# Routing folded into the combination stage, rows kept in one scratch by expert, expert tiles unrolled, results scattered straight to the output

## The chip, the cores and the metric

The kernel runs on one core of a Trainium2 chip. The metric is device microseconds (us) of one execution. The engines are PE (TensorE: PE the matmuls, PEld their weight loads), DVE (VectorE), ACT (ScalarE), POOL (GpSimd) and SP (SyncE, which here only issues DMAs). Each engine works through its own queue in order; semaphores tie the queues together.

## The reference, cut to what matters

```python
x = q                                                  # [2, 2048, 256] f32: N = 4096 rows
x = x + attention(layernorm(x), Wq, Wk, Wv, Wo, bq, bk, bv, bo, rel_table)   # 16 heads of 16
x = x + ffn(layernorm(x), w1, b1, w2, b2, wr, br)

def ffn(x):                                            # x: [4096, 256]
    logits = x @ wr + br                               # 8 experts
    top_p, top_i = top_k(softmax(logits), 2)
    gate = top_p[:, 0] / (top_p[:, 0] + top_p[:, 1])
    out = 0
    for e in range(8):
        h = gelu(x @ w1[e] + b1[e])                    # 256 -> 1024, exact gelu
        out += where(top_i[:, 0] == e, (h @ w2[e] + b2[e]) * gate[:, None], 0)
    return out
```

Each row uses only its best expert; the second best enters the gate alone.

## The kernel before

Six functions run one after the other, each in a block of its own with a barrier of all engines at its end: `project` (queries, keys and values into HBM), `attend` (32 head-batches of 16 key tiles; leaves the turned context in the scratch `ct`), `combine`, `route`, `experts`, `gather`.

In `attend`, POOL first fills parts of the scratch with zeros: band columns, and with five DMAs the whole of `xs` (L557 to L558); behind these it writes the identity with which PE turns things. SP's queue holds the stage's loads and stores, head-batch by head-batch.

`combine` (L831) has 16 rounds of 2 x 128 rows. SP loads x and the turned context of a round (four DMAs into `c_ct`). POOL adds the output bias to x (L902). PE multiplies the context by Wo (L942, 8 matmuls into `c_po`). DVE adds the two (L971: the residual sum, `x1`), takes statistics (L974, L978); ACT takes the root (L920); DVE the reciprocal (L990) and the normal rows (L994, `c_xn`). PE turns these (L950), ACT copies the turned rows out (L927), PE multiplies them by the router's weights (L958), and DVE adds the router's bias two rounds later (L986). In each round ACT and DVE also split one of the 16 weight halves (w1 or w2 of an expert, 1 MB from HBM into `c_raw`) into two float16 parts: ACT the high one (L923), DVE the low one (L982). SP stores both `x1` and `xn` to HBM. The constants (Wo, bo, wr, br) are loaded at the stage's start.

`route` (L999) takes the logits of all rows at once: best, second, one-hot, rank within the expert (two matmuls with a triangle and with ones, then scans, L1102), the expert's start (L1103), the slot of each row, the expert that owns each tile of 128 slots, the gate. An expert's slots are padded to whole tiles, so there are 39 tiles at most, 40 with the pair's. SP reads all of `xn` back (4 MB), POOL scatters it in 32 indirect DMAs of 128 rows to the slots (L1046), and waits for them.

`experts` (L1121) is a loop over 20 pairs of tiles: SP loads a tile of slots (L1168, `e_xs`); PE turns it (L1204); ACT and DVE split it into two float16 parts (L1255, L1279); PE takes the first layer in 48 small matmuls (L1215), ACT Gelu with its bias (L1266), DVE splits the result (L1288, L1290), PE takes the second layer in 24 matmuls (L1226), DVE scales and adds the bias (L1297), SP stores `y`. Which expert's weights a tile uses, each engine reads from `owner` with a register load (on PE L1230, two at the head of a pair). POOL has nothing to do. PE's order within a pair is: first layer of both, turns of the next two, second layer of both.

`gather` (L1307): POOL gathers y by slot in 32 indirect DMAs (L1323), DVE multiplies by the gate and adds `x1` (L1332), SP stores the output in four parts.

Of the kernel before, what the change touches and what calls it, by code (L numbers as in the profile page):

```python
# [13 lines left out]
ds = bass.ds  # L14
# [47 lines left out]
SLOTS = (SLOT_TILES + 1) * P  # L62
# [259 lines left out]
def scratch(nc):  # L322

    def dram(name, shape, dt):
        return nc.dram_tensor(name, shape, dt, kind="Internal").ap()

    return {
        "q": dram("q_stack", [H, PR, N], fp16),
        "k": dram("k_stack", [H, PR, N], fp16),
        "terms": dram("q_terms", [2, 2 * ST, 3, P], fp16),  # L330
        "rel": dram("rel_stack", [PR, RW], fp16),
        "band": dram("band_rows", [2, S, BW], fp32),
        "num": dram("ctx_sums", [B, E, S], fp32),
        "den": dram("ctx_weights", [BH, S], fp32),
        "inv": dram("ctx_inverses", [BH, S], fp32),
        "ct": dram("ctx_turned", [B, E, S], fp32),
        "x1": dram("x_attended", [N, E], fp32),
        "xn": dram("x_normal", [N, E], fp32),
        "xs": dram("x_slots", [SLOTS, E], fp32),
        "y": dram("y_slots", [SLOTS, E], fp32),  # L340
    }

def attend(nc, hbm, v_all):

    with ExitStack() as ctx:
# [31 lines left out]
        ident_done, const_done, rel_in, zeros_done, zeros_stored, slots_zero = (  # L378
            sem(f"a_{n}") for n in ("ident_done", "const_done", "rel_in", "zeros_done", "zeros_stored", "slots_zero"))
# [30 lines left out]
        with nc.Block() as block:  # L410

            @block.sync
            def _(sp):
# [94 lines left out]
                for n in range(BH):  # L508
# [41 lines left out]
            def _(pool):  # L550
# [6 lines left out]
                for t in range(0, SLOTS, 8 * P):  # L557
                    pool.dma_start(hbm["xs"][t:t + 8 * P].rearrange("(p t) e -> p (t e)", p=P), zeros[:]).then_inc(slots_zero, 16)  # L558
# [54 lines left out]
                pool.wait_ge(slots_zero, 16 * (SLOTS // (8 * P)))  # L613
# [214 lines left out]
WS = 64.0  # L828

def combine(nc, io, hbm, w1, w2, logits):  # L831

    with ExitStack() as ctx:
# [3 lines left out]
        wo, wr = sb("c_wo", [P, 2, E]), sb("c_wr", [P, 2, NE])  # L838
        bo, br, eps = sb("c_bo", [P, E]), sb("c_br", [P, NE]), sb("c_eps", [P, 1])
        raw = [sb(f"c_raw{i}", [P, 2 * FI]) for i in range(2)]  # L840

        x, ct = sb("c_x", [P, 2, B, E]), sb("c_ct", [P, 2, B, 2, P])
        xb, x1, xn = sb("c_xb", [P, 2, B, E]), sb("c_x1", [P, 2, B, E]), sb("c_xn", [P, 2, B, E])
        stats, mv, sd, rs = sb("c_stats", [P, B, 6]), sb("c_mv", [P, B, 2]), sb("c_sd", [P, B]), sb("c_rs", [P, B])
        xnt = sb("c_xnt", [P, 2, B, 2, P])
        ps = lambda n, s: ctx.enter_context(nc.psum_tensor(n, s, fp32))
# [3 lines left out]
        ident_done, consts_in, eps_done = sem("c_ident_done"), sem("c_consts_in"), sem("c_eps_done")  # L850
        raw_in, hi_done, lo_done = [sem(f"c_raw_in{i}") for i in range(2)], sem("c_hi_done"), sem("c_lo_done")
        x_in, ct_in, stored = ([sem(f"c_{n}{k}") for k in range(2)] for n in ("x_in", "ct_in", "stored"))
        xb_done, o_done, x1_done, stats_done, mv_done, sd_done, rs_done, xn_done, turned, xnt_done, lp_done, l_done, tick = (
            sem(f"c_{n}") for n in ("xb", "o", "x1", "stats", "mv", "sd", "rs", "xn", "turned", "xnt", "lp", "l", "tick"))

        x_h = io["L0_attn_q"].rearrange("b (t p) e -> p t b e", p=P)
        rows = lambda name: hbm[name].rearrange("(b t p) e -> p t b e", p=P, b=B)
        ct_h = hbm["ct"].rearrange("b (m p) s -> p b m s", p=P)

        with nc.Block() as block:  # L860

            @block.sync
            def _(sp):
                sp.dma_start(wo[:], io["L0_attn_Wo"].rearrange("(c p) n -> p c n", p=P)).then_inc(consts_in, 16)
                sp.dma_start(bo[:], io["L0_attn_bo"].rearrange("(a n) -> a n", a=1).to_broadcast([P, E])).then_inc(consts_in, 16)

                def load(i):
                    k = i % 2
                    sem_wait(sp, xb_done, i - 1)
                    sp.dma_start(x[:, k], x_h[:, i]).then_inc(x_in[k], 16)  # L870
                    sem_wait(sp, o_done, i - 1)
                    for b in range(B):
                        sp.dma_start(ct[:, k, b], ct_h[:, b, :, i * P:(i + 1) * P]).then_inc(ct_in[k], 16)

                def store(i):
                    k = i % 2
                    sp.wait_ge(x1_done, i + 1)
                    sp.dma_start(rows("x1")[:, i], x1[:, k]).then_inc(stored[k], 16)
                    sp.wait_ge(xn_done, B * i + B)
                    sp.dma_start(rows("xn")[:, i], xn[:, k]).then_inc(stored[k], 16)  # L880
# [3 lines left out]
                sp.dma_start(wr[:], io["L0_ffn_wr"].rearrange("(c p) n -> p c n", p=P)).then_inc(consts_in, 16)  # L884
                sp.dma_start(br[:], io["L0_ffn_br"].rearrange("(a n) -> a n", a=1).to_broadcast([P, NE])).then_inc(consts_in, 16)
                for i in range(ST):
                    if i + 2 < ST:
                        load(i + 2)
                    store(i)
                for k in range(2):  # L890
                    sp.wait_ge(stored[k], 16 * ST)

            @block.gpsimd
            def _(pool):
                make_ident(pool, ident, ident_done)
                pool.wait_ge(consts_in, 64)
                for i in range(ST):
                    k = i % 2
                    pool.wait_ge(x_in[k], 16 * (i // 2) + 16)
                    sem_wait(pool, x1_done, i - 1)  # L900
                    for b in range(B):
                        mm = pool.tensor_tensor(xb[:, k, b], x[:, k, b], bo[:], ALU.add)  # L902
                        if b == B - 1:
                            mm.then_inc(xb_done, 1)

            @block.scalar
            def _(act):
                def load(e):
                    for k in range(2):
                        sem_wait(act, lo_done, 2 * e - 1 + k)  # L910
                        act.dma_start(raw[k][:].rearrange("p (c n) -> p c n", c=(2, 8)[k]),
                                      io[("L0_ffn_w1", "L0_ffn_w2")[k]][e].rearrange("(c p) n -> p c n", p=P)).then_inc(raw_in[k], 16)

                load(0)
                act.wait_ge(eps_done, 1)
                for i in range(ST + 1):
                    if i < ST:
                        act.wait_ge(mv_done, B * i + B)
                        sem_wait(act, rs_done, i)
                        act.activation(sd[:], mv[:, :, 1], ACT.Sqrt, bias=eps[:]).then_inc(sd_done, 1)  # L920
                        e, k = i // 2, i % 2
                        act.wait_ge(raw_in[k], 16 * e + 16)
                        act.activation((w1, w2)[k][0][:, e], raw[k][:], ACT.Copy, scale=WS).then_inc(hi_done, 1)  # L923
# [4 lines left out]
                    if i % 2 == 1 and i + 1 < ST:  # L928
                        load(i // 2 + 1)

            @block.tensor
            def _(pe):
                pe.wait_ge(ident_done, 2)
                pe.wait_ge(consts_in, 64)
                for i in range(ST + 2):
                    if i < ST:
# [6 lines left out]
                        mm.then_inc(o_done, 1)  # L943
                    if 1 <= i <= ST:
# [7 lines left out]
                    if i >= 2:  # L952
# [6 lines left out]
                        mm.then_inc(lp_done, 1)  # L959

            @block.vector
            def _(dve):
                dve.memset(eps[:], EPS).then_inc(eps_done, 1)
                dve.wait_ge(consts_in, 64)
                for i in range(ST + 2):
                    k = i % 2
                    if i < ST:
                        dve.wait_ge(o_done, i + 1)
                        dve.wait_ge(xb_done, i + 1)
                        sem_wait(dve, stored[k], 32 * (i // 2))  # L970
                        dve.tensor_tensor(x1[:, k], po[k][:], xb[:, k], ALU.add).then_inc(x1_done, 1)  # L971
                        dve.wait_ge(x1_done, i + 1)
                        for b in range(B):
                            dve.bn_stats(stats[:, b], x1[:, k, b]).then_inc(stats_done, 1)  # L974
                        sem_wait(dve, sd_done, i)
                        wait_apart(dve, stats_done, B * i + B, tick)
                        for b in range(B):
                            dve.bn_aggr(mv[:, b], stats[:, b]).then_inc(mv_done, 1)  # L978
                        e, kw = i // 2, i % 2
                        hi, lo = (w1, w2)[kw]  # L980
                        dve.wait_ge(hi_done, i + 1)
                        dve.scalar_tensor_tensor(out=lo[:, e], in0=raw[kw][:], scalar=WS, in1=hi[:, e], op0=ALU.mult, op1=ALU.subtract)\  # L982
                           .then_inc(lo_done, 1)
                    if i >= 2:
# [392 lines left out]
```

## Time and profile before

| | |
|---|---|
| median of 3 runs | 2235.93 us (2235.86 to 2238.06) |
| profiled execution, its own time | 2236.37 us |
| its span in the trace | 2234.5 us |
| busy, share of the span | PE 86%, DVE 71%, ACT 66%, POOL 55% |
| mean granted clock of TensorE | 0.92 |

The profile is of one execution. Its span runs from the first to the last traced event, and its own time has 1.87 us more. The busy share of the span is a mean over stages with different limits, so the views by stage are what is read below.

### The profile page before, as it was taken

To read this page: it belongs to the slowest core of one execution; us is meant where nothing else is said; L and a number is where in the kernel's file an instruction comes from. 1 tells how busy PE (TensorE), PEld (TensorE's weight loads), DVE (VectorE), ACT (ScalarE), POOL (GpSimd) and SP (SyncE) were. 2 spreads that over 40 slices of the span, in tenths; PEclk is the share of its full clock that TensorE was granted. 3 is DMA by queue.
4 is the path that set the end of the run, shared out by engine and by line. 5 is a ranking of instruction groups with operands and counts; after the bars stand their busy time and mean duration, and the time that the engine had idled before them with its cause. 6 is when DMAs were issued, how large, how long until landed. Compare 5 with 4: busy or idle time off the path is not lost. (4 is left out here: it accounts for less than half of the span.)

```text
span 2234.5 us, 42825 instructions
## 1 busy us (share of the span) xinstructions
PE 1930.8 (86%) x14195; PEld 841.2 (38%) x14196; DVE 1589.8 (71%) x2795; ACT 1481.1 (66%) x3059; POOL 1235.5 (55%) x1586
## 2 busy tenths in 40 slices
PE   6868999999999999999999999999955623999990
PEld 3521333333333333333333333333324423777770
DVE  3468899999999999999999999999106631333332
ACT  2212898999899989998999899989833311333330
POOL 3256677777777777777777777777202333000005
PEclk9965999999999999999999999999976656999995
DMA  4476676677667766777677667775427842111107
GB/s 111 150 213 222 159 197 190 186 199 189 196 187 195 196 193 187 193 197 194 187 190 194 198 186 189 198 196 174 125 81 232 255 159 81 34 32 38 38 26 228
DMA packets 341854, 368.41 MB, mean 165 GB/s; under 512 B 35168, under 2 KB 314160, under 8 KB 340912
## 3 DMA queue, kind: packets, MB, share of 16 engines
q1 hardware_dynamic: 326112, 331.56, 53.2%
q0 software_dynamic: 5072, 17.88, 2.5%
q10 hardware_dynamic: 10496, 16.78, 2.4%
q8 instruction: 94, 1.54, 0.3%
q14 instruction: 80, 0.66, 0.1%
HBM read 203.82 MB, written 153.92 MB: 160 GB/s over the span
## 5 line engine op out<-in xcount | busy, mean ns | idle before, releaser
L776 DVE TENSOR_REDUCE a_top<-a_m 128x1 f32<-128x512 f32 x2048 | 1272.7, 681 | 114.7 <-PE a_m L637 103.7
L761 ACT ACTIVATE a_p<-a_sc 128x512 f32<-128x512 f32 x2048 | 1109.8, 605 | 135.1 <-PE a_sc L658 54.7
L637 PE MATMUL a_m<-a_mk,a_mq 48*128 48x512 f16 x2048 | 724.9, 394 | 18.6 <-DVE a_top L776 18.5
L676 PE MATMUL a_o<-a_p,a_v 128*32 128x512 f32 x4096 | 546.5, 606 | 0.7 <-ACT a_p L761 0.7
L658 PE MATMUL a_sc<-a_ql,a_kk 51*128 51x512 f16 (+3 forms) x1280 | 414.1, 350 | 0.8 <-ACT a_p L761 0.5
L564 POOL TENSOR_SCALAR a_over<-a_diff 128x512 f32<-128x512 f32 (+2 forms) x384 | 365.0, 950 | 33.6
L658 PE MATMUL a_sc<-a_qr,a_kk 51*128 51x512 f16 (+3 forms) x1152 | 337.5, 346 | 0.2
L747 ACT ACTIVATE a_stage<-a_r 128x384 f32<-128x384 f32 x512 | 251.5, 491 | 81.0 <-PE a_r L630 64.7
L666 PE MATMUL a_sc<-a_ident,a_band 128*128 128x128 f32 x1472 | 273.7, 293 | 0.0
L637 PEld LDWEIGHTS a_m<-a_mk,a_mq 48*128 48x128 f16 x2048 | 191.6, 94 | 143.9 <-DVE a_top L776 87.3
L658 PEld LDWEIGHTS a_sc<-a_ql,a_kk 51*128 51x128 f16 x1280 | 116.9, 93 | 296.2 <-ACT a_p L761 232.7
L666 PEld LDWEIGHTS a_sc<-a_ident,a_band 128*128 128x128 f32 x1472 | 152.0, 141 | 186.3 <-issue 186.3
L1266 ACT ACTIVATE e_g<-e_ph,e_b 128x128 f32<-128x128 f32 x320 | 91.0, 369 | 189.2 <-PE e_ph L1215 189.2
L1323 POOL DMA_INDIRECT g_y<-y_slots,slot x32 | 33.5, 1046 | 321.2 <-PEq L1318 311.8
L630 PE MATMUL a_r<-a_rel,a_mq 48*128 48x384 f16 x512 | 171.6, 335 | 25.2 <-POOL a_ident L90 14.9
L658 PEld LDWEIGHTS a_sc<-a_qr,a_kk 51*128 51x128 f16 x1152 | 93.1, 94 | 265.0 <-ACT a_p L761 219.1
L566 POOL TENSOR_TENSOR a_fold<-a_over,a_stage 128x512 f32<-128x512 f32 x128 | 162.6, 1270 | 10.7
L562 POOL TENSOR_TENSOR a_diff<-a_stage 128x512 f32<-128x512 f32 x128 | 163.1, 1274 | 0.1
L562 POOL TENSOR_TENSOR a_diff<-a_fold 128x256 f32<-128x256 f32 (+1 forms) x256 | 151.2, 590 | 20.1
L1288 DVE CAST e_gh<-e_g 128x1024 f16<-128x1024 f32 x40 | 27.8, 694 | 152.3 <-ACT e_g L1266 152.3
L587 POOL TENSOR_TENSOR a_acc<-a_stage 128x4 f32<-128x4 f32 x128 | 26.3, 206 | 197.9 <-issue 172.2
L676 PEld LDWEIGHTS a_o<-a_p,a_v 128*32 128x32 f32 x4096 | 80.8, 108 | 116.8 <-issue 115.8
(163 smaller groups left out, 1997.6 us busy)
## 6 DMA issues: line engine op xcount, KB each, us to landing
band_rows<-a_stage SPq DMA_DIRECT2D x128, 764.0 KB, 4.7
a_band<-band_rows SPq DMA_DIRECT2D x128, 512.0 KB, 4.6
a_band<-band_rows SPq DMA_DIRECT2D x128, 256.0 KB, 5.6
c_raw<-in_L_ffn_w ACTq DMA_DIRECT2D x16, 1024.0 KB, 9.2
a_mq<-q_stack SPq DMA_DIRECT2D x64, 192.0 KB, 5.3
a_kk<-k_stack SPq DMA_DIRECT2D x64, 192.0 KB, 3.9
a_v<-v_all SPq DMA_DIRECT2D x32, 256.0 KB, 4.5
a_mk<-k_stack SPq DMA_DIRECT2D x64, 96.0 KB, 5.4
```

The costliest lines, as they stand in the source:

```text
L562: pool.tensor_tensor(diff[:, :, 0:w], a, b, ALU.subtract).then_inc(tree, 1)
L564: pool.tensor_scalar(over[:, :, 0:w], diff[:, :, 0:w], 0.0, None, ALU.max).then_inc(tree, 1)
L566: pool.tensor_tensor(to, over[:, :, 0:w], b, ALU.add).then_inc(tree, 1)
L630: pe.matmul(rb[:, 0:RW], mq[at, k, t * P:(t + 1) * P], rel[at], start=True, stop=True).then_inc(rel_out, 1)
L637: pe.matmul(ring[(4 * T + x) % 3][:], mq[at, k, t * P:(t + 1) * P], mk[at, k, c0:c0 + 4 * P], start=True, stop=True).then_inc(to_take, 1)
L658: mm = pe.matmul(to[:, (i0 - lo) * P:(i1 - lo) * P], kk[at, k, j * P:(j + 1) * P], q[at, k, c0:c0 + (i1 - i0) * P], start=i0 == lo, stop=T ...
L666: mm = pe.matmul(sc[(4 * (ST * n + j) + x) % 3][:, (i - 4 * bank) * P:(i - 4 * bank + 1) * P], band[:, i, c0:c0 + P], ident[:], start=Fals ...
L676: mm = pe.matmul(o[VC * g:VC * g + VC, :], v[:, k, j], pb[:, s % 2, 4 * P * g:4 * P * (g + 1)], start=j == 0, stop=True, skip_group_check= ...
L747: act.activation(stage[:, y % 2, t], rb[:, 0:RW], ACT.Copy).then_inc(evac, 1)
L761: act.activation(pb[:, s % 2, 4 * P * bank:4 * P * (bank + 1)], sc[u % 3][:], ACT.Exp, scale=SOFT).then_inc(exps, 1)
L776: dve.tensor_reduce(top[:, k, t, quarter_:quarter_ + 1], ring[(4 * T + x) % 3][:], AX.X, ALU.max).then_inc(taken, 1)
L1266: act.activation(g[:, k, n], ph[k][:, n], ACT.Gelu, bias=b1[:, ds(e[k] * IC + n, 1)], scale=1.0 / WS)\
```

## The change

`route` and `gather` go; `combine` and `experts` take their work.

*Rows.* The scratches `x1`, `xn`, `xs` and `y` become one, `xs`, of rows of 260 words: the 256 of the residual sum x1, then its mean, reciprocal deviation, gap between best and second logit, and the row's number. Each expert has room for N + 128 rows in it, so a row's place needs no knowledge of the other experts' counts: it is the expert's next free row. The zero-fill of `xs` goes; eight DMAs fill 128 rows behind each expert's last with rows whose number is N.

*First loads.* Nine loads (Wo, bo, wr, br, b1 and the first four tiles of x) are issued on SP inside `attend`, in the last head-batch but one.

*The combination.* Scoring, choosing and placing run in the same rounds, skewed: in DVE's round i stand the sum of i, the normalisation of i-1, the logits of i-3, and then by turns the choice for a group of two rounds or its placing. DVE's sum writes straight into a ring of GR = 3 groups of rows; an even round waits until the group three earlier has been scattered. PE's rounds hold the products of i, the ranking of a group (14 small matmuls, odd rounds), the turns of i-1, the logits of i-2. POOL adds biases two rounds ahead, writes the row numbers and scatters a group in four indirect DMAs. Only experts 0 to 3 are split here, a half every two rounds.

*The experts.* The loop over pairs becomes 39 tiles written out. SP loads 128 rows of 260 words from the tile's first row (a register load each) into a ring of 8. POOL normalises tile t+5 and then scatters the finished rows of tile t-2 to the output by row number (numbers of N and above are dropped). PE's order is register load, first layer of t, turns of t+2, second layer of t-2. ACT takes a Tanh per tile for the gate, 0.5 (1 + tanh(gap / 2)); DVE adds bias, multiplies by the gate and adds x1 in two operations. Experts 4 to 7 are loaded by SP and split in tiles 0, 2, 4 and 5.

The core of the diff (new parts of the order; the unchanged arithmetic is cut):

```diff
 def attend(...):
...
+                    if n == BH - 2:
+                        load_next(sp)
...
-                for t in range(0, SLOTS, 8 * P):
-                    pool.dma_start(hbm["xs"][t:t + 8 * P].rearrange("(p t) e -> p (t e)", p=P), zeros[:]).then_inc(slots_zero, 16)
                 make_ident(pool, ident, ident_done)
...
+EARLY = 4
+XR, GR = 4, 3
...
 def combine(...):            # SP
+                sp.wait_ge(tail_done, 1)
+                for e in range(NE):
+                    t = sp.value_load(tail[0:1, e:e + 1], min_val=e * ROOM, max_val=e * ROOM + N)
+                    sp.dma_start(hbm["xs"][ds(t, P)], fill[:]).then_inc(filled, 16)
+                sp.wait_ge(filled, 16 * (NE + 1))
...
+                def send(r):                                     # POOL
+                    k = r % GR
+                    pool.wait_ge(slot_done, r + 1)
+                    pool.wait_ge(gap_done, r + 1)
+                    pool.wait_ge(named, r + 1)
+                    for q in range(4):
+                        pool.indirect_dma_start(out=hbm["xs"], out_offset=bass.IndirectOffsetOnAxis(ap=slot[:, k, q:q + 1], axis=0),
+                                                in_=row[:, k, q], in_offset=None, bounds_check=SPARE - 1, oob_is_err=True).then_inc(sent[k], 16)
+                for r in range(GROUPS + 2):
+                    for i in (2 * r + 2, 2 * r + 3):
+                        if i < ST:
+                            bias(i)
+                    if r < GROUPS:
+                        name(r)
+                    if r >= 2:
+                        send(r - 2)
...
+                    if i >= 5 and i % 2 == 1:                    # PE, behind the products of i
+                        rank((i - 5) // 2)
...
+                def attended(i):                                 # DVE
+                    k, to = i % 2, mine(i)
+                    dve.wait_ge(o_done, i + 1)
+                    dve.wait_ge(xb_done, i + 1)
+                    if i % 2 == 0:
+                        sem_wait(dve, sent[i // 2 % GR], 64 * (i // 2 // GR))
+                    dve.tensor_tensor(to[:, :, 0:E], po[k][:], x[:, i % XR], ALU.add).then_inc(x1_done, 1)
...
                 for i in range(ST + 2):
                     if i < ST:
+                        attended(i)
+                    if 1 <= i <= ST:
+                        normal(i - 1)
+                    if i >= 3:
+                        scored(i - 3)
+                    if i >= 4 and i % 2 == 0:
+                        choose(i // 2 - 2)
+                    if i >= 5 and i % 2 == 1:
+                        place((i - 5) // 2)
+                    if i < ST and i % 2 == 1:
+                        low(i)
+                scored(ST - 1)
+                choose(GROUPS - 1)
+                place(GROUPS - 1)
...
 def experts(...):
+        RING, AHEAD = 8, 5
...
+                for t in range(T):                               # SP
...
+                    if t >= RING - 2 and EARLY + t - RING + 3 < NE:
+                        load_weights(EARLY + t - RING + 3)
+                    first = sp.value_load(first_row[0:1, t:t + 1], min_val=0, max_val=SPARE)
+                    sem_wait(sp, stored[k], 16 * (t // RING))
+                    sp.dma_start(row[:, k], hbm["xs"][ds(first, P)]).then_inc(row_in[k], 16)
...
+                for t in range(AHEAD):                           # POOL
+                    normal(t)
+                for t in range(T + 2):
+                    if t + AHEAD < T:
+                        normal(t + AHEAD)
+                    if t >= 2:
+                        store(t - 2)
...
+                for t in range(T + 2):                           # PE
+                    if t < T:
+                        e = pe.value_load(owner[0:1, t:t + 1], min_val=0, max_val=NE - 1)
+                        first[t] = up(t, e)
+                    if t + 2 < T:
+                        turn(t + 2)
+                    if t >= 2:
+                        down(t - 2, first.pop(t - 2))
...
+                    act.activation(bend[:, t % 4:t % 4 + 1], row[:, t % RING, GAP:GAP + 1], ACT.Tanh, scale=0.5).then_inc(bend_done, 1)
```

## Rows read from the trace of the kernel before

**Rows 1.** Windows by stage: stretch, length, PE, PEld, DVE, ACT, POOL, clock, DMA, GB/s.
```profile
1674.12:1787.31 113.19, 68.95 (x260) 54.28 (x259) 72.08 (x138) 37.45 (x42) 34.22 (x28) 0.67 0.78 241
1787.31:1808.46 21.15, 13.18 (x52) 11.74 (x52) 9.99 (x23) 5.87 (x7) 0.00 (x0) 0.50 0.43 140
1808.46:1869.27 60.81, 0.58 (x2) 0.14 (x2) 10.15 (x37) 1.51 (x2) 33.53 (x38) 0.50 0.40 138
...
1877.82:2177.40 299.58, 274.12 (x2956) 235.29 (x2956) 104.28 (x158) 102.64 (x359) 0.00 (x0) 0.99 0.10 34
2177.40:2234.50 57.10, 0.05 (x1) 0.00 (x0) 13.45 (x33) 0.00 (x0) 33.46 (x32) 0.54 0.69 223
```

**Rows 2.** Timeline of attention's start: start us, busy us, operation, [idle before, releaser].
```profile
144.61 5.47 DVE L776 TENSOR_REDUCE a_top<-a_m 128x1 f32<-128x512 f32 x9 [1.80 <-PE a_m L637]
```

**Rows 3.** Timeline of the combination's start, DVE.
```profile
1674.12 0.69 DVE L971 TENSOR_TENSOR c_x<-c_po,c_xb 128x512 f32<-128x512 f32 x1 [17.97 <-PE c_po L942]
```

**Rows 4.** Instructions by tile, of the turned context `c_ct`: its loads' landing.
```profile
DMA to landing us min/median/max: 2.2/6.0/9.9
```

**Rows 5.** Timeline of one round (low clock), then two of PE at full clock.
```profile
1690.10 0.68 DVE L971 TENSOR_TENSOR c_x<-c_po,c_xb 128x512 f32<-128x512 f32 x1
...
1690.24 1.12 PE L950 MATMUL c_pn<-c_ident,c_xn 128*128 128x128 f32 x4 [3.27 <-DVE c_xn L994]
...
1691.70 0.25 DVE L978 BATCH_NORM_AGGREGATE c_mv<-c_stats 128x2 f32<-128x6 f32 x2
...
1692.71 3.76 PE L942 MATMUL c_po<-c_wo,c_ct 128*128 128x256 f32 x8
...
1697.77 0.73 DVE L994 TENSOR_SCALAR c_xn<-c_x,c_mv,c_rs 128x256 f32<-128x256 f32 x2
...
1738.43 0.66 PE L950 MATMUL c_pn<-c_ident,c_xn 128*128 128x128 f32 x4 [1.32 <-DVE c_xn L994]
...
1739.74 1.97 PE L942 MATMUL c_po<-c_wo,c_ct 128*128 128x256 f32 x8
```

**Rows 6.** Timeline of routing, DVE: one of its small operations.
```profile
1816.58 0.17 DVE L1103 TENSOR_TENSOR r_start<-r_end,r_room 128x8 f32<-128x8 f32 x1
```

**Rows 7.** Instructions by line, L1046: ns min/median/max, first and last start.
```profile
L1046 POOLq MOVE  x32: 29/29/29, 1823.1 to 1848.1; - x32
L1046 POOL DMA_INDIRECT x_slots<-r_xn,slot x32: 969/973/1131, 1824.0 to 1863.7; - x32
```

**Rows 8.** The same line's DMAs.
```profile
DMA to landing us min/median/max: 2.4/2.4/2.6
```

**Rows 9.** Instructions by line, L1023: POOL's drain at routing's end.
```profile
L1023 POOLq DRAIN  x1: 2668/2668/2668, 1866.4 to 1866.4; - x1
```

**Rows 10.** Timeline of PE over one pair of expert tiles.
```profile
2013.44 0.33 PE L1215 MATMUL e_ph<-e_xh,w1h 128*128 128x128 f16 x2 [1.03 <-issue]
...
2021.68 0.27 PE L1226 MATMUL e_py<-w2h,e_gh 128*128 x1
...
2028.47 0.34 PE L1215 MATMUL e_ph<-e_xh,w1h 128*128 128x128 f16 x2 [1.03 <-issue]
```

**Rows 11.** Instructions by line, L1230: PE's register load per tile.
```profile
L1230 PEldq TENSOR_LOAD <-owner x40: 299/301/492, 1876.0 to 2162.5; - x40
```

**Rows 12.** Instructions by line, L1168: the tiles' loads.
```profile
DMA to landing us min/median/max: 2.0/2.1/4.9
```

**Rows 13.** Groups by line and shape, POOL: an operation of one row tile's size.
```profile
L564 POOL TENSOR_SCALAR a_over<-a_diff 128x256 f32<-128x256 f32 x128 | 108.0, 844 | 11.2
```

**Rows 14.** Instructions by tile, `c_xb`: POOL's bias sums.
```profile
L902 POOL TENSOR_TENSOR c_xb<-c_x,c_bo x32: 721/726/2775, 1670.3 to 1784.2; 128x256 f32<-128x256 f32 x32
```

**Rows 15.** The page's DMA issues: KB each, median us to landing.
```profile
c_raw<-in_L_ffn_w ACTq DMA_DIRECT2D x16, 1024.0 KB, 9.2
```

**Rows 16.** Timeline of ACT, the combination's first table load.
```profile
1676.07 1.28 ACT L920 ACT_TABLE_LOAD   x1 [31.45 <-DVE c_mv L978]
1677.37 0.29 ACT L920 ACTIVATE c_sd<-c_mv,c_eps 128x2 f32<-128x2 f32 x1
```

More of the change, by code:

```diff
@@ L882, in _ @@
                 load(0)
                 load(1)
[L884 to L891, printed above, removed]
+                sp.wait_ge(fill_done, 2)
@@ L896, in _, with bias @@
[L896 to L904, printed above, removed]
+                def bias(i):
+                    pool.wait_ge(x_in[i % XR], 16 * (i // XR) + 16)
+                    for b in range(B):
+                        mm = pool.tensor_tensor(x[:, i % XR, b], x[:, i % XR, b], bo[:], ALU.add)
+                    mm.then_inc(xb_done, 1)
@@ L916, in _ @@
+                load(0, 0)
+                load(0, 1)
+                act.wait_ge(b1_turned, 1)
+                act.activation(b1[:], pb1[:], ACT.Copy).then_inc(b1_done, 1)
                 for i in range(ST + 1):
@@ new lines, in normal @@
+                def normal(i):
+                    k, to = i % 2, mine(i)
+                    dve.wait_ge(sd_done, i + 1)
+                    dve.reciprocal(to[:, :, RSTD], sd[:, k]).then_inc(rs_done, 1)
+                    dve.wait_ge(rs_done, i + 1)
+                    sem_wait(dve, turned, i - 1)
+                    for b in range(B):
+                        dve.tensor_scalar(xn[:, k, b], to[:, b, 0:E], to[:, b, MEAN:MEAN + 1], to[:, b, RSTD:RSTD + 1],
+                                          ALU.subtract, ALU.mult).then_inc(xn_done, 1)
@@ L1114, in _ @@
-                then(dve.tensor_copy(owner[:], ownf[:]))
-                dve.wait_ge(ex_done, 1)
-                then(dve.tensor_scalar(ex[:], ex[:], 1.0, None, ALU.add))
-                then(dve.reciprocal(gate[:], ex[:]))
-def experts(nc, io, hbm, w1, w2, owner):
+                then(dve.tensor_tensor_scan(end[:], ione[:], room[:], 0.0, ALU.mult, ALU.add))
+                then(dve.tensor_tensor(past[:], starts_at[:], each(end[:], SLOT_TILES), ALU.is_ge))
+                then(dve.tensor_reduce(ownf[:], past[:], AX.X, ALU.add))
@@ new lines, in _ @@
+                then(dve.tensor_scalar(own7[:], ownf[:], float(NE - 1), None, ALU.min))
+                dve.tensor_copy(owner[:], own7[:]).then_inc(tables, 1)
+                then(dve.tensor_tensor(past[:], past[:], each(room[:], SLOT_TILES), ALU.mult))
+                then(dve.tensor_reduce(skip[:], past[:], AX.X, ALU.add))
+                then(dve.tensor_tensor(skip[:], starts_at[:, :, 0], skip[:], ALU.subtract))
+                then(dve.scalar_tensor_tensor(out=rowf[:], in0=ownf[:], scalar=float(ROOM), in1=skip[:], op0=ALU.mult, op1=ALU.add))
@@ L1240, in _ @@
-                for k in range(2):
-                    turn(0, k)
-                tile_pairs(pe, tiles)
+                for t in range(2):
+                    turn(t)
+                first = {}
+                for t in range(T + 2):
[6 more added lines that the diff above has]
+                        down(t - 2, first.pop(t - 2))
@@ L1252, in high @@
+                def high(t):
                     act.wait_ge(xt_done, t + 1)
                     sem_wait(act, h_done, 2 * (t - 1))
[L1255 to L1269 removed]
@@ L1271, in _, with middle @@
-                for k in range(2):
-                    high(0, k)
-                tile_pairs(act, tiles)
+                    act.activation(xh[:, t % 2], px[t % 2][:], ACT.Copy).then_inc(xh_done, 1)
+                def middle(t):
+                    k = t % 2
+                    e = act.value_load(owner[0:1, t:t + 1], min_val=0, max_val=NE - 1)
+                    sem_wait(act, gl_done, t - 1)
+                    for n in range(IC):
+                        if n % HC == 0:
+                            act.wait_ge(h_done, 2 * t + n // HC + 1)
+                        act.activation(g[:, k, n], ph[k][:, n], ACT.Gelu, bias=b1[:, ds(e * IC + n, 1)], scale=1.0 / WS).then_inc(g_done, 1)
@@ new lines, in _ @@
+                act.activation(warm[:], b1[:, 0:1], ACT.Gelu)
+                for t in range(2):
+                    high(t)
+                for t in range(T):
+                    if t in split_at:
+                        high_weights(split_at[t])
+                    middle(t)
+                    act.wait_ge(row_in[t % RING], 16 * (t // RING + 1))
+                    sem_wait(act, gate_done, t - 3)
+                    act.activation(bend[:, t % 4:t % 4 + 1], row[:, t % RING, GAP:GAP + 1], ACT.Tanh, scale=0.5).then_inc(bend_done, 1)
+                    if t + 2 < T:
+                        high(t + 2)
@@ L1344, in build @@
+                for t in range(2):
+                    low(t)
+                for t in range(T + 2):
+                    if t in split_at:
+                        low_weights(split_at[t])
+                    if t < T:
+                        split(t)
+                    if t + 2 < T:
+                        low(t + 2)
+                    if t >= 2:
+                        finish(t - 2)
 def build(nc, io, out):
```

566 lines of the change are left out of this document (257 added, 309 removed).

## The prediction, made before the result was known

> **What bounds the kernel now.** I read the stages first [rows 1]; a stretch's columns are the engines' busy time, then the granted clock of TensorE as a share of 2.4 GHz. Attention ends at 1656.0 us and the change hardly touches it. The 578 us behind it are a chain of stages with a barrier between each two: the combination, 113.2 us from its first residual sum to the one of round 14; 21.2 us more to its barrier; 60.8 us of routing, in which PE is busy 0.58 us and POOL 33.5; 299.6 us of experts, PE busy for 274; and 57.1 us of gathering, with no matmul at all. So two stretches are POOL's issue of 32 indirect DMAs each, and only in the experts is PE the bound. In one round of the combination [rows 5] the next residual sum (L971) starts right behind the normalisation (L994), 8.32 us after the one before: DVE, ACT and the weights' split take turns. In the experts [rows 10] two first-layer products and two turns run from 2013.44 to 2021.68, two second-layer products to 2027.43, and then PE stands for 1.03 us ("issue") until 2028.47: 15.03 us for a pair of tiles.
>
> **The change, part by part.** A(i) is the start of round i's residual sum, and the sum is against the profiled span of 2234.5 us.
>
> Attention: five zero-fills leave POOL's queue ahead of the identity that PE waits for. DVE stood 1.80 us for the first product [rows 2], and its own fills end about then, so at most 1.8 is won; I take -1.7, between 0 and -1.8. The nine early loads sit on SP in the last head but one, where SP waits for scores anyway: nothing, up to 2 if band rows queue behind them.
>
> Filling the combination: DVE waited 17.97 us for its first sum [rows 3], to 1674.12, behind constants. Now only the turned context has to land: second issue at 0.45, landing 2.2 us at best (median 6.0) [rows 4], then eight matmuls at the low clock, 3.76 [rows 5]. 6.5 instead of 18.1: -11.6 (between -12 and -7.8).
>
> The rounds. DVE's part of one is the sum with statistics, 1690.10 to 1691.95 = 1.85, plus the normalisation of the round before, about 1.05 with its reciprocal [rows 5]. New is the order: PE's products for round i+1 now stand in its queue behind the turn of round i-1, which waits for this round's normalisation. That chain (turn, logits, product) is 1690.24 to 1696.47 = 6.24 at 1.2 GHz and 1738.43 to 1741.71 = 3.28 at 2.4 [rows 5], so a round is 2.9 + 0.25 + 6.24 = 9.4 or 6.4; half of each gives 7.9. DVE's new ranking fits in the shadow: choosing is ten small operations per two rounds and placing is five, at some 0.21 apiece (0.17 [rows 6] and the step to the next), and only one weight half is split per two rounds.
>
> What does not fit is the buffer of rows. Three groups of two rounds exist; the sum of an even round 2r, r >= 3, waits until group r-3 has been scattered, and that group is placed only in round 2r-1, the one directly ahead. DVE's queue is in order, so the normalisation behind this sum, and through it PE, waits as well. From the place, a scatter costs POOL's start 0.87 (estimate: the step from POOL's first address move at 1823.1 to the first scatter at 1824.0), three pitches of 1.27, and 2.4 from last issue to landing [rows 7, 8]: 7.1. Two rounds are then 2.9 + 6.5 (after such a stall PE has stood for some 5 us, so the low clock) + 2.9 + 0.2 + 1.0 (place) + 7.2 = 20.7, against 16.2 now (2 x 113.2/14). With A(1) at 3.5, A(2) 8.0 later (no logits yet), three rounds of 7.9, 11.3 to A(6) and four double rounds, A(0) to A(14) takes 3.5 + 8.0 + 23.7 + 11.3 + 82.8 = 129.3 against 113.2: **+16**. Bounds: the fast chain in every even round gives 17.7 a pair, a scatter 2 us later gives 23: -15 to +10 on this term.
>
> The end of the combination. From A(14): 9.4 to A(15), 6.5 of round 15, then choosing and placing of the last two groups with PE's ranking between, 10.7: 26.6 to the last place. Routing's slots stood 32.1 after A(14): -5.5. Behind it: before, 49.9 to the experts' barrier. Now four scatters 7.1, POOL's drain 2.7 [rows 9], barrier 0.6: 10.4; SP's eight tail fills run beside them (load of a register 0.30 [rows 11], assertion and issue 0.6, eight times, plus 2 to land: 9.4). **-39.5** (-33 to -41).
>
> The experts' start: 8.6 before, 1869.27 to 1877.82 [rows 1]. Now register and row load 2.7 [rows 12], normalisation 0.84 [rows 13], turn, split: 5.8: -2.8.
>
> The tiles. Per tile I take half of the two first-layer products and turns, 8.24/2 = 4.12, and 2.62 for the second layer (24 matmuls at 0.109; the second of a pair waited some 0.25 for DVE, which has two tiles' time now): 6.74. The register load, 0.30 with about 0.2 of checks [rows 11], falls either behind the second layer, during which PE's sequencer gets ahead, or on the path: 6.7 to 7.25. I take 6.85, since the second layer leaves it the time. DVE's 104.3/40 = 2.6 and ACT's 102.6/40 = 2.6 us per tile [rows 1] leave room for the gate (three small operations) and for experts 4 to 7, whose halves arrive while tiles run; a pair of 1 MB loads needs 9.2 us to land [rows 15] and each waits for the split before, so I add 4 (0 to 15) where tile 7 waits for expert 7, and 2 for the first tile at the low clock. 39 x 6.85 + 6 = 273 against 299.6: **-26.5** (-39 to -5).
>
> The end: 57.1 us of gathering go. Left: gate and residual on DVE 1.1, a scatter 0.9 + 2.4, drain 2.7: 7.4, so **-49.7**; here the price is well known.
>
> Sum: -1.7 - 11.6 + 16.1 - 5.5 - 39.5 - 2.8 - 26.5 - 49.7 = -121.2, a span of 2113.3. The profiled run took 2236.37, 1.87 above its span and 0.4 above the median of 2235.93: 2115.2, so **2115 us**.
>
> **The rivals.** (a) *POOL's ring sets the experts' pace.* POOL normalises tile t+5 and then stores tile t-2; the row of t+5 is loaded only when t-3, stored just before, has landed. Start 0.3 + landing 2.4 + SP 0.13 + row 2.1 [rows 12] + normalisation 0.84 [rows 13] = 5.8, or 6.4 with a start of 0.87: under 6.85, but not by much. A POOL operation of this size has taken 0.73 and 2.78 [rows 14], the latter beside DVE's weight split; at that price the ring is 7.8 and 34 tiles cost 0.95 each: 2147. For it: the margin is 1 us. Against: DVE is busy 40% of the time at most.
>
> (b) *The same ring, at the worst of every row, makes it slower than before.* Start 0.87, landing 2.6, row 4.9 (its longest, with other loads about), operation 2.78: 11.3 a tile, 34 x 4.45 = 151 more: 2266. It decides from 10.4 a tile, where the 121 are used up. Against: the long rows need traffic, and in the experts the DMA engines are 10% busy [rows 1].
>
> (c) *The scatter is early enough.* If the wait in even rounds costs nothing beyond the round's own chain, nine rounds at 7.9 replace 11.3 + 82.8: 23 less, 2092. Against: the wait and the place are one round apart in the code; for: nothing in this trace has scatters beside DVE work.
>
> (d) *The gate's Tanh evicts Gelu's table.* A table load is 1.28 us, and the next activation starts 0.02 behind it [rows 16]. No row has Tanh. Two loads per tile make ACT 2.6 + 0.3 + 2.6 = 5.5: still under PE's 6.85, and no loss. By that ACT would take 2.9 + 5.3 = 8.2 a tile and the time would be 39 x 1.35 = 53 more, 2168. The row that shows the drain hidden speaks against this price.
>
> (e) *It does not do what it says:* the stages' waits come back in full elsewhere, as a stall of 3 us in each tile. No row shows such a stall.
>
> **How the numbers follow.** The forecast 0.62, with its own range of 2090 to 2135; (a) 0.18; (c) 0.10; (d) 0.05; (b) 0.03; (e) 0.02. The range for 8 in 10 leaves out the lower end of (c), (b), (d)'s upper part and (a) beyond 8 us: 2082 to 2165. A difference counts from 0.2%, 4.5 us: faster 0.95, same 0.02, slower 0.03.
>
> **What would show it.** The timeline after: the first residual sum 6 to 7 us behind attention's end; even rounds from the sixth on in which DVE stands some 5 to 7 us, released by the rows' scatter, and double rounds of about 20 us; a combination that is longer round by round though half the weight work has left it; no stretch with POOL alone; first-layer matmuls in the experts at a period of 6.7 to 7.2 us without PE's gap of 1 us; one ACT_TABLE_LOAD for Gelu, or two per tile by (d); a last scatter and drain within 8 us of the last matmul. Wrong it would be if the tile period is above 7.5 (the ring, then POOL waits for rows), if DVE does not stand in even rounds, or if attention itself moves by more than 3 us.

## The result, and the profile after

The changed kernel took 2117.72 us (median of 4 runs, 2113.36 to 2124.46) against 2236.99: a ratio of 0.947, 95% interval 0.944 to 0.950. The forecast was 2115. A second batch of the same kernel gave 2118.46. In the first batch the runs before lie within 3 us and those after within 11; in the later batches the kernel before spreads over 3 to 9 us (7 to 9 runs) and the changed one over 14 (4 runs). The spread is taken up below.

Windows by stage of the profiled run after (columns as in [rows 1]): filling, rounds up to A(14), last place, barrier, the experts' start, first tiles, the other tiles, end.

```profile
1647.69:1654.31 6.62, 4.24 (x10) 3.31 (x11) 0.06 (x2) 1.64 (x3) 6.32 (x18) 0.50 0.70 202
1654.31:1791.72 137.41, 81.84 (x330) 66.56 (x329) 62.32 (x197) 24.50 (x34) 46.56 (x55) 0.56 0.41 126
1791.72:1815.31 23.59, 14.45 (x94) 13.19 (x94) 15.96 (x67) 4.18 (x6) 7.65 (x8) 0.50 0.39 116
1815.31:1827.00 11.69, 0.00 (x0) 0.00 (x0) 4.40 (x19) 0.00 (x0) 5.43 (x6) 0.50 0.51 175
1827.00:1834.03 7.03, 1.35 (x5) 0.58 (x5) 0.42 (x1) 2.24 (x5) 2.94 (x4) 0.50 0.57 194
1834.03:1884.00 49.97, 48.27 (x532) 42.82 (x533) 38.06 (x43) 34.91 (x89) 19.56 (x11) 0.95 0.48 156
1884.00:2116.50 232.50, 217.55 (x2352) 187.78 (x2350) 102.20 (x196) 82.47 (x309) 88.26 (x64) 1.00 0.12 35
2116.50:2122.70 6.20, 0.00 (x0) 0.00 (x0) 0.91 (x2) 0.00 (x0) 0.98 (x1) 0.73 0.01 1
```

Against [rows 1], the two stretches with PE idle, 60.81 and 57.10 us, are gone; what is left of them is 11.69 and 6.20. The combination's rounds are longer, 137.4 us for 113.2. Two rounds of it, in the timeline of DVE:

```profile
1734.25 0.69 DVE L1080 TENSOR_TENSOR c_row<-c_po,x_tiles 128x512 f32<-128x512 f32 x1 [3.96 <-PE c_po L1038]
...
1737.69 0.17 DVE L1122 CAST c_slot<-c_slotf 128x4 uint32<-128x4 f32 x1
1737.77 2.28 DVE L1127 SCALAR_TENSOR_TENSOR w1l<-raw,w1h 128x2048 f16<-128x2048 f32 x1
1747.64 0.69 DVE L1080 TENSOR_TENSOR c_row<-c_po,x_tiles 128x512 f32<-128x512 f32 x1 [7.59 <-DMA x_rows<-c_row,c_slot]
...
1756.56 0.69 DVE L1080 TENSOR_TENSOR c_row<-c_po,x_tiles 128x512 f32<-128x512 f32 x1 [4.39 <-PE c_po L1038]
```

The even round's sum stands 7.59 us and is released by the rows' scatter; the odd one 4.39, released by PE. POOL in the same stretch:

```profile
1738.67 2.26 POOL L965 DMA_INDIRECT x_rows<-c_row,c_slot  x1 [11.42 <-DVE c_slot L1122]
1741.24 0.99 POOL L965 DMA_INDIRECT x_rows<-c_row,c_slot  x1 [0.31 <-issue]
1742.54 0.98 POOL L965 DMA_INDIRECT x_rows<-c_row,c_slot  x1 [0.30 <-issue]
1743.83 0.98 POOL L965 DMA_INDIRECT x_rows<-c_row,c_slot  x1 [0.30 <-issue]
```

By steps, in us against the profiled run before; the second column of traces is the changed kernel run again, unedited:

| step | forecast | first trace | second trace |
|---|---|---|---|
| attention's end | -1.7 | -8.4 | -5.3 |
| filling | -11.6 | -11.4 | -11.5 |
| A(0) to A(14) | +16.1 | +24.2 | +23.6 |
| to the last place | -5.5 | -8.5 | -8.6 |
| to the experts' first matmul | -42.3 | -39.7 | -39.5 |
| tiles | -26.5 | -17.1 | -27.8 |
| end | -49.7 | -50.9 | -50.9 |
| sum | -121.2 | -111.8 | -120.0 |

### The profile page after: what moved, and what is told of

It is laid out like the page before. It is cut to its first block and busy times, and to the rows that moved or that the text cites. A ratio compares the mean times of both kernels' runs of the same rounds, so it can differ in the third digit from the quotient of the medians.

```text
span 2122.7 us, 42654 instructions
## 1 busy us (share of the span) xinstructions
PE 1937.1 (91%) x14231; PEld 849.6 (40%) x14231; DVE 1603.8 (76%) x2929; ACT 1482.4 (70%) x3088; POOL 1305.8 (62%) x1639
## 5 line engine op out<-in xcount | busy, mean ns | idle before, releaser
L1322 ACT ACTIVATE e_g<-e_ph,b 128x128 f32<-128x128 f32 x312 | 88.6, 370 | 142.5 <-PE e_ph L1276 131.9
L625 PE MATMUL a_r<-a_rel,a_mq 48*128 48x384 f16 x512 | 171.7, 335 | 16.7 <-POOL a_ident L89 12.4
L1237 POOL TENSOR_SCALAR x_tiles<-e_row 128x256 f32<-128x256 f32 x39 | 69.7, 1788 | 156.1 <-DMA e_row<-x_rows 151.3
L1371 DVE SCALAR_TENSOR_TENSOR first_wo<-e_py,e_b 128x256 f32<-128x256 f32 x39 | 16.6, 425 | 123.3 <-DMA out<-first_wo,e_row 122.2
```

Source lines behind the costliest of these rows:

```text
L625: pe.matmul(rb[:, 0:RW], mq[at, k, t * P:(t + 1) * P], rel[at], start=True, stop=True).then_inc(rel_out, 1)
L1237: pool.tensor_scalar(xs[:, t % XS], row[:, k, 0:E], row[:, k, MEAN:MEAN + 1], row[:, k, RSTD:RSTD + 1], ALU.subtract, ALU.mult).then_inc(x ...
```

## The experiments

**Attention.** The kernel before with its fills late:

```diff
-                for t in range(0, SLOTS, 8 * P):
-                    pool.dma_start(hbm["xs"][t:t + 8 * P]..., zeros[:])
...
+                    if 8 <= n < 8 + SLOTS // (8 * P):      # behind head-batch n
+                        t = (n - 8) * 8 * P
+                        pool.dma_start(hbm["xs"][t:t + 8 * P]..., zeros[:])
```

> The kernel before, with its five 1 MB zero-fills issued one each in head-batches 8 to 12 instead of ahead of everything. Theory T1 (the fills' bytes delay the first band rows: ACT stood 12.92 us for a band store in the trace of before, 6.98 in that of after): first products 1.9 us earlier and that wait about 6 us shorter, 7 to 9 us in all, so 2228 to 2230. Rival (only their place in POOL's queue costs): 1.9 us, 2235.

2228.79 against 2237.28, 0.9965 (0.9952 to 0.9978): 5 to 11 us, so the fills' place in POOL's queue (1.9) isn't all. And the kernel before once more:

> The kernel before once more, unedited, for a second trace of attention, whose end came at 1656.0 us in the first one and at 1647.7 to 1655 in the traces with the zero-fill gone or late. Theory T1 (the fill costs some 4 us in the traces, and what more the times say is not in attention): 1655 to 1658. Rival (attention's end varies by itself as much): below 1653.

Its attention ended at 1660.5, later than either expectation. The wait of ACT for the first band store (attention's rows, on their way through the scratch), in the timelines of the two traces before, of late_fill and of the changed kernel:

```profile
174.07 0.49 ACT L747 ACTIVATE a_stage<-a_r 128x384 f32<-128x384 f32 x1 [12.92 <-DMA band_rows<-a_stage]
```
```profile
177.11 0.49 ACT L747 ACTIVATE a_stage<-a_r 128x384 f32<-128x384 f32 x1 [16.31 <-DMA band_rows<-a_stage]
```
```profile
168.45 0.49 ACT L748 ACTIVATE a_stage<-a_r 128x384 f32<-128x384 f32 x1 [9.94 <-DMA band_rows<-a_stage]
```
```profile
164.70 0.49 ACT L742 ACTIVATE a_stage<-a_r 128x384 f32<-128x384 f32 x1 [6.98 <-DMA band_rows<-a_stage]
```

With the fills ahead, 12.9 and 16.3; in the 12 traces without them there, 7.0 to 11.3. The store itself takes 22.7 and 26.1 us from issue to landing with them, 16.7 to 21.1 without. Attention ends at 1656 and 1660 with them, at 1647.7 to 1655.1 without. So T1's mechanism holds: 5 MB of zeros on the DMA queues held up the first band rows. Its size is less sure: the wait is 3.0 and 6.4 us shorter in late_fill where 6 was said, and late_fill's trace also has 109.5 us from A(0) to A(14) against 113.2 and 112.2 before, where no fill is involved. The 7 to 11 us that are left of the wait were not pursued; POOL's four fills of band columns, which stay, land 1.5 to 1.7 us ahead of that store in late_fill and in both traces of the changed kernel.

**The rounds.** Two edits, each alone and both together:

```diff
-XR, GR = 4, 3
+XR, GR = 4, 5                               # gr5, gr5_early, all
...
+                product(0)                  # PE; gr3_early, gr5_early, all
                 for i in range(ST + 2):
-                    if i < ST:
-                        ...                 # products of round i
+                    if i + 1 < ST:
+                        product(i + 1)
...
-        RING, AHEAD = 8, 5
+        RING, AHEAD = 12, 5                 # ring12_free, all
```

> The changed kernel with a ring of five groups of rows instead of three. Theory T2 (an even round waits for the scatter of the group placed one round before): the five stalls of 7.6 us in the sums of the even rounds become the 4.4 us of the odd ones or less, a pair of rounds takes 17.5 us instead of 22, A(0) to A(14) 112 to 118 instead of 137, and the time 2095 to 2100. Rival (POOL, which issues four scatters and four bias sums in two rounds, is late next, or the clock of 1.2 GHz sets the rounds anyway): less than 8 us, above 2109.

2099.62 (ratio to before 0.938, 0.936 to 0.940). A(0) to A(14) is 112.8 us, and no sum waits for a scatter any more:

```profile
1736.19 0.69 DVE L1080 TENSOR_TENSOR c_row<-c_po,x_tiles 128x512 f32<-128x512 f32 x1 [1.83 <-PE c_po L1038]
1745.70 0.69 DVE L1080 TENSOR_TENSOR c_row<-c_po,x_tiles 128x512 f32<-128x512 f32 x1 [3.13 <-PE c_po L1038]
1753.34 0.69 DVE L1080 TENSOR_TENSOR c_row<-c_po,x_tiles 128x512 f32<-128x512 f32 x1 [1.83 <-PE c_po L1038]
```

T2 holds: 18 us. A pair takes 17.1, and every sum that still waits is released by PE.

> PE's products one round ahead, three groups as in the changed kernel. Theory T8 (two limits in turn: the scatter of the group ahead, some 10 us from its place to the sum that waits for it, and the chain on PE): odd rounds 5 to 6 us instead of 8.9, even ones still at the scatter, 12 to 13, a pair 17 to 18 instead of 22: 2085 to 2095. Rival (the chain on PE alone was the limit and the scatter's wait hid behind it): 2055 to 2065, as with five groups.

2091.52 (0.933, 0.932 to 0.935). The odd rounds fall to 4.4 us, the even ones wait at the scatter:

```profile
1715.71 0.69 DVE L1084 TENSOR_TENSOR c_row<-c_po,x_tiles 128x512 f32<-128x512 f32 x1 [6.58 <-DMA x_rows<-c_row,c_slot]
1720.15 0.69 DVE L1084 TENSOR_TENSOR c_row<-c_po,x_tiles 128x512 f32<-128x512 f32 x1
1734.64 0.69 DVE L1084 TENSOR_TENSOR c_row<-c_po,x_tiles 128x512 f32<-128x512 f32 x1 [6.50 <-DMA x_rows<-c_row,c_slot]
```

T8's time holds, its even rounds were 12 to 13 and came out at 14 to 14.8. There are two limits, one behind the other.

> Five groups and PE's products one round ahead, the experts as in the changed kernel (8 row buffers). Theory T4: all of the 36 us by which the rounds were shorter with the products ahead stands without the larger ring of the experts, 2062 to 2066, and the 12 row buffers are worth the rest, some 8. Rival (the ring of the experts is worth nothing in the time, as the run of 12 buffers alone said): 2055, as with all three.

2055.08 (0.919, 0.917 to 0.921): neither wait is left, and DVE is busy for 65.9 of the 73.8 us from A(0) to A(14), at a clock of 0.84 instead of 0.56.

```profile
1658.80:1732.64 73.84, 55.46 (x332) 46.29 (x331) 65.90 (x198) 24.29 (x34) 42.34 (x51) 0.84 0.75 228
```

> Five groups, 12 row buffers, and PE's products for round i+1 issued ahead of the turns of round i-1 instead of behind them. Theory T4 (the chain of turn, logits and products at the low clock sets the odd rounds): without it a round is PE's own work, some 6.6 us at 1.2 GHz, or DVE's, some 6: 14 rounds in 85 to 95 us instead of 137, and with the rows of the ring 2030 to 2045. Rival (the rounds are DVE's and POOL's, or the products wait for the loads of the context): no better than the two rings alone, 2065 or above.

2054.83 (0.918, 0.916 to 0.920), short of T4's 2045 and the same as without the larger ring of the experts. The rounds did their part, 77.2 us where T4 said 85 to 95; what is missing is what T4 counted for the ring. Alone, the groups give 18 us and the order 27; together they give 63, since each leaves the other's wait behind. Both versions beat the changed kernel by 3%.

**The tiles.**

> The changed kernel with 12 row buffers in the experts instead of 8 (the loads of weights stand two buffers from the ring's end, so four rows later in SP's queue). Theory T3 (PE's 30 us of waiting for POOL's normalised rows come from the ring: 17.5 at tile 7, whose row stands behind the weights of expert 6, and 12 spread over the later tiles): 25 to 30 us less, 2088 to 2093. Rival (the split of experts 4 to 7 sets the first tiles, and PE's own work the later ones): less than 8, above 2109.

2119.93 (0.948, 0.946 to 0.950): nothing, the rival's answer. The expectation had also misread the 17.5 us: that wait runs from the combination's last matmul to the experts' first turn. PE's waits for normalised rows over the whole span, and POOL's normalisations, with 8 buffers (first and second trace) and with 12:

```profile
PE e_px L1264 <- POOL x_tiles L1237: 29.8, 12, 17.5
L1237 POOL TENSOR_SCALAR x_tiles<-e_row x39: 1215/1808/5280, 1830.4 to 2090.2; 128x256 f32<-128x256 f32 x39
```
```profile
PE e_px L1264 <- POOL x_tiles L1237: 21.1, 6, 17.6
L1237 POOL TENSOR_SCALAR x_tiles<-e_row x39: 1216/1771/5223, 1833.0 to 2083.8; 128x256 f32<-128x256 f32 x39
```
```profile
PE e_px L1264 <- POOL x_tiles L1237: 18.2, 2, 17.7
L1237 POOL TENSOR_SCALAR x_tiles<-e_row x39: 1217/1220/4998, 1833.8 to 2068.2; 128x256 f32<-128x256 f32 x39
```

> The changed kernel once more, unedited, for a second trace. Theory T9 (the ring of eight row buffers is at its margin, so it costs some 10 us in some runs, as in the first trace, and 1 or 2 in others): the results' span of the experts, 261.9 us in the first trace, may come out near 252, and the time varies by 5 us or more between runs. Rival (the ring costs the same in each run): 260 to 264 again.

2118.46 (2117.24 to 2131.34). T9 holds: the results' span, first to last, was 251.2 us in this trace and 261.9 in the first. From the experts' first matmul to the last result, the eight traces with 8 buffers and this experts' code have 272 to 275 us six times and 283 and 285 twice; with 12 buffers 275 and 273. By the lines above, PE's waits for rows behind the first turn are 12.3 us in the first trace, 3.5 in the second and 0.5 with 12 buffers. The larger ring takes the waits away, but PE's turns then come at a median of 6.87 and 6.92 us (from tile 8 on) where the eight traces have 6.80 to 6.82, so from a good run little is won; why was not looked into. Two traces with 12 buffers are too few to show that long ones no longer come.

Then the splits of experts 4 to 7, left out with their loads:

```diff
-then(dve.tensor_scalar(own7[:], ownf[:], float(NE - 1), None, ALU.min))
+then(dve.tensor_scalar(own7[:], ownf[:], float(EARLY - 1), None, ALU.min))
...
-        split_at = {max(2 * (e - EARLY) - (e == NE - 1), 0): e for e in range(EARLY, NE)}
+        split_at = {}
...
-                    if t >= RING - 2 and EARLY + t - RING + 3 < NE:
-                        load_weights(EARLY + t - RING + 3)
...
```

> The changed kernel without the loads and splits of experts 4 to 7 in the first tiles; rows of these experts are computed with the weights of expert 3, so that part of the result is left out. Theory T7 (the halves arrive while the tiles run and cost some 4 us, most of it in the fourth result's 11.3 us): 4 to 6 us less, 2112 to 2114, the first four results 6.8 us apart. Rival (they hold up SP's rows and POOL too, 10 to 18 us): 2100 to 2108.

2117.49 (0.946, 0.945 to 0.948), no difference in the time. That leaves T7 open: attention ended at 1654.0 in this trace and at 1647.7 and 1650.8 in the two of the changed kernel, 3 to 6 us later, as much as T7's 4 to 6. From the experts' first matmul to the last result the trace has 270.5 us, 1 to 4 less than six of the eight above and 12 to 14 less than the other two. The first results come evenly, 6.7 to 6.9 us apart; in the eight, the 11.2 to 11.4 between the third and the fourth is in part made up only at the end (3.3 to 3.4 and 5.7 to 6.0 before results 35 and 36).

The trace also points to where PE's waits come from. With the same 8 buffers there is next to none behind the first turn:

```profile
PE e_px L1262 <- POOL x_tiles L1235: 18.2, 2, 17.8
L1235 POOL TENSOR_SCALAR x_tiles<-e_row x39: 1219/1223/1650, 1834.8 to 2070.2; 128x256 f32<-128x256 f32 x39
```

From tile 8 on a normalised row stands ready 12 to 14 us ahead of its turn on PE; in each of the eight traces with the splits it is 0.1 to 1.2. In those, the rows of tiles 6 to 8 stand behind weights in SP's queue and take 4.5 to 6.8 us to land instead of 2.1; POOL's lead is gone after them and isn't won back. With 12 buffers (ring12_free) the late rows are those of tiles 10 to 13, and 12 us of lead or more are left.

**The first loads**, back behind the barrier:

```diff
-            attend(nc, hbm, v_all, lambda sp: load_first(sp, io, first, first_in, x, x_in))
+            attend(nc, hbm, v_all, lambda sp: None)
...
+                load_first(sp, io, first, first_in, x, x_in)
                 load(0)
```

> The changed kernel with its nine first loads issued at the combination's start again instead of in attention's last head-batch but one. Theory T5 (the early loads alone shortened the filling of the combination, 18.1 us before and 6.6 after): A(0) comes some 17 to 18 us behind attention's end, 11 us more, 2129. Rival (the context's loads set the filling anyway, and x and the constants land beside them): less than 3 us, below 2121.

2127.38 (0.950, 0.949 to 0.952), 9 us more; the filling is 13.7 instead of 6.6:

```profile
1667.49 0.69 DVE L1081 TENSOR_TENSOR c_row<-c_po,x_tiles 128x512 f32<-128x512 f32 x1 [13.66 <-PE c_po L1039]
```

T5 is right in part: the early loads are worth 7 us of this stage where 11 were expected. The other 4.3 us are saved without them. In the kernel before, ACT issues two weight halves of 1 MB each from 1656.02 on, beside the constants; in this run it does so from 1663.59 on, behind the first context. That this is what saves them was not tried.

**The scatters**, with `GR = 8` and all sends behind the loop over groups:

> The changed kernel with eight groups of rows (none is used twice, so no sum waits for a scatter) and all 32 scatters issued on POOL after the rounds instead of beside them. Theory T6 (beside the rounds the scatters cost nothing but the wait for the ring): against the five-group ring's 2099.6 it pays 28 scatters at 1.28 us = 36 more, 2135, with the same rounds. Rival (the scatters beside the rounds cost the rounds time through POOL and the DMA queues): rounds 10 us or more shorter than with five groups, and 2125 or below.

2096.58 (0.937, 0.936 to 0.939), which decides nothing: POOL came to the sends inside the rounds, at 1757.4 us, and had 25 of 32 out by the last place at 1792.5 (the next expectation says 30, a miscount). With `pool.wait_ge(slot_done, GROUPS)` ahead of them:

> As the run with all scatters behind the rounds, but POOL now waits for the last place before the first of them, which the other did not: there they began at 1760 us, inside the rounds, and 30 of 32 were out at the last place. Theory T6: 28 more scatters at 1.28 us behind the last place, 36 us more than the five-group ring's 2099.6, 2132 to 2136. Rival (the rounds give some of it back, or the scatters in a row are faster): below 2126.

2136.12 (0.954, 0.953 to 0.956), 36.5 above the five groups: T6 holds. Rounds A(0) to A(14) are 110.2 and 111.8 us against 112.8, so beside rounds of this length a scatter costs next to nothing. Beside the shorter rounds of gr5_early it was not tried.

## Why the prediction held, step by step

*End and routing.* 90 of the 120 us come from the two stretches in which POOL issued 64 indirect DMAs; 92 were forecast for them. Their price was in rows, 1.28 us apiece (the prediction has 1.27). The end took 6.2 where 7.4 was said (its terms as listed add up to 7.1). From A(14) to the last place it took 3 us less than forecast, 2.5 of it behind A(15). From the last place to the first matmul 2.5 to 2.7 us more was needed than the two terms gave (10.4 + 5.8). Both paths of the first were priced too low. POOL still had a scatter of the group before to issue at the last place (27 of 32 were out), and its drain ends 11.6 us behind the place. SP's eight fills, put at 9.4 beside it (as listed, 9.2), are issued every 1.24 us and not every 0.9; the last lands 11.8 behind the place. Of the second term, a normalisation takes 1.22 us where [rows 13] gave 0.84.

```profile
1816.50 9.00 SPq L922 DMA_DIRECT2D x_rows<-c_fill  x8
```

*The rounds.* The mechanism is the one forecast, DVE at the ring of three groups with PE behind it, and `gr5` shows it. The size was low by 8 us. The step that failed is the scatter: 7.1 was said, and from the slots (ready at 1737.86) to the sum at 1747.64 it is 9.8. The start is 0.8 as estimated; the first of the four takes 2.26 instead of 0.98, beside the weights' split that DVE starts right behind the place; from the last issue to the sum it is 3.8, not 2.4. Over the five even rounds that makes 10 us; the odd ones, 8.8 where the working has 9.4, give 2 back. [rows 7] and [rows 8] came from a stretch with nothing else on DVE or the queues. Rival (c) is what `gr5` makes true: 2092 was said for it, 2099.6 measured.

*Attention.* "At most 1.8 is won" is the step that was wrong. It counted the fills as instructions on POOL's queue and not as 5 MB on the DMA engines. The row was there to read: ACT's 12.92 us for a band store, a line that the argument passed by. By the prediction's own signs ("if attention itself moves by more than 3 us") this part is wrong: it moved by 5.3 and 8.4. This error and that of the rounds have opposite signs, so the total is nearer than its terms, which is luck.

*The tiles.* 273 was said. The second trace has 271.8, the first 282.5. The turns of PE in the second come at a period of 6.81:

```profile
2030.32 0.41 PE L1264 MATMUL e_px<-e_ident,x_tiles 128*128 128x128 f32 x2
...
2037.13 0.41 PE L1264 MATMUL e_px<-e_ident,x_tiles 128*128 128x128 f32 x2
```

Rival (a) is right as a mechanism: in all eight traces with this experts' code PE's turns follow POOL's normalisations by 0.1 to 1.2 us from tile 8 on. It is far from its price of 32 us: PE waits 3.5 us for rows in the second trace and 12.3 in the first. Its cycle was given as 5.8 to 6.4; by the medians after it is 0.17 to the scatter, 2.5 to its landing, 2.1 for the row and 1.8 for the normalisation, 6.6 without SP's steps, so the margin to PE's 6.8 is 0.2 us and not 1. With so little margin a lead that is lost isn't won back, and `four_split`, a single trace, points to where it is lost: at the rows behind the weights of experts 5 to 7. In the first trace ten waits of 0.5 to 1.6 us follow, in the second four of 0.3 to 1.0; what makes the difference stays open. The term for the weights' split (4, 0 to 15) is 1 to 4 in six traces and 12 to 14 in two, by that one trace of `four_split`; the times don't resolve it.

*Rival (d)* is out: the experts have one table load, for Gelu, and no later one in 39 tiles with a Tanh and eight Gelu each. The Trainium skill, ScalarE: Activation LUTs, Table sets: the hidden batching unit, does not list tanh beside gelu; this trace says that the two need no switch.

```profile
1827.55 1.28 ACT L1325 ACT_TABLE_LOAD   x1 [18.33 <-PEq L900]
```

*Open.* Late fills shortened the time by 8.5 us (5 to 11), the traces show 4 to 9 us in attention, which itself varies by 7 between runs. Why the second batch had one run of 2131 was not tried.

## What to carry to other kernels

A ring's depth is to be counted from the step that frees a slot, with the engine's queue order in it: three groups looked like six rounds of slack and were one round. When two waits lie in series, as the ring and PE's order here, taking one away shows less than its price, and both have to go. A ring whose cycle is nearly the period of the engine that it feeds kept its lead in these traces but never won one back, so what stands ahead of its loads in a queue counts. A large early transfer that nobody waits for still has a price where the first small ones queue with it.

## What the hardware showed

POOL's operations stretch beside some of DVE's. A normalisation took 1.22 us with 12 buffers, where it falls between DVE's operations, and 1.8 with 8, where it starts inside one; in the first trace, timeline of both engines:

```profile
1929.55 1.23 DVE L1357 TENSOR_TENSOR e_gl<-e_g,e_gh 128x1024 f16<-128x1024 f32 x1
1930.04 1.84 POOL L1237 TENSOR_SCALAR x_tiles<-e_row 128x256 f32<-128x256 f32 x1 [3.74 <-DMA e_row<-x_rows]
```

DVE's operation ends at 1930.78, and 1.84 less that wait of 0.74 is 1.10. In this trace 28 normalisations start inside such an operation of L1357 (two inputs in SBUF), and each ends 1.09 to 1.10 us behind its end; in `four_split` 19 start inside DVE's L1349 or L1371 (one input in SBUF, one in PSUM), and all take 1.22. The scatter's 2.26 fits too: the split beside it ends at 1740.05, 1.38 after the scatter's start, and 0.88 is left. So it is in six of the eight groups, 2.24 to 2.28; the first scatters of the last two start beside no split and take 0.97. The Trainium skill, SBUF — State Buffer, Who interferes with whom, says that a DVE instruction with two SBUF inputs and a GpSimd instruction that reads SBUF exclude each other, and the later one blocks until the first is over; the normalisations agree with it. It infers there that a `tensor_tensor`, which has two such inputs, does not hold up a DMA's descriptors; the scatters of this trace, beside a `scalar_tensor_tensor` with two, speak against that.
